# Two graph layers on 8192 nodes: another order of the block work beside the first two rows

**Trace summary.** How to read it: one execution, slowest core, us unless ns; L and a number is a source line. 1 busy time by engine, 2 the same in 40 slices (tenths; PEclk the granted TensorE clock), 3 DMA queues, 4 the chain that set the end, 5 groups by cost and what they waited for, 6 DMA issues and landing times.

```text
span 1463.8 us, 25214 instructions
## 1 busy us (share of the span) xinstructions
PE 1409.9 (96%) x9728; PEld 689.2 (47%) x9728; DVE 871.7 (60%) x1568; ACT 843.8 (58%) x1537; POOL 313.4 (21%) x728
## 2 busy tenths in 40 slices
PE   5999999999999999999999999999999999999993
PEld 4444345555454545444444444444444444444441
DVE  4777767666575756565555646455454554445477
ACT  3888877766675646464645546445454444444277
POOL 5344333303030303030210303003011030030057
PEclk8999999999999999999999999999999999999997
DMA  9555677879696969697776878678787687877793
GB/s 311 200 213 212 231 264 262 330 267 359 233 379 244 362 229 372 236 352 260 319 286 264 334 287 349 240 290 325 295 327 284 267 316 280 311 297 287 269 421 123
DMA packets 61998, 420.31 MB, mean 287 GB/s; under 512 B 7090, under 2 KB 11379, under 8 KB 11509
## 3 DMA queue, kind: packets, MB, share of 16 engines
q1 hardware_dynamic: 61878, 418.69, 74.6%
HBM read 416.57 MB, written 2.10 MB: 286 GB/s over the span
## 4 chain that ended last, share of the span: by engine, by line
PE 85%; issue 4%; DVE 4%; POOLq 3%; ACT 2%; POOL 2%; DMA 0%; SPq 0%; DVEq 0%
PE bank L395 27%; PE bank L423 14%; PE bank L409 14%; PE bank L333 14%; PE bank L336 14%; POOLq L937 3%; POOL one_and_x L1027 1%; DVE h L846 1%; ACT bank L598 1%; PE bank L435 1%; DVE neighbour_t L784 0%; PE bank L454 0%; PE bank L447 0%; DVE q_row_swapped L855 0%; DVE x_of_row L856 0%
## 5 line engine op out<-in xcount | busy, mean ns | idle before, releaser
L598 ACT ACTIVATE bank<-bank,score_constants 128x512 f32<-128x512 f32 x1024 | 709.9, 750 | 532.9 <-PE bank L336 531.2
L708 DVE TENSOR_TENSOR product<-bank,adjacency_ring 128x512 f32<-128x512 f32 x1024 | 664.4, 688 | 267.9 <-ACT bank L598 266.4
L395 PE MATMUL bank<-product,h 128*64 128x512 f32 x2048 | 488.5, 593 | 0.0
L333 PE MATMUL bank<-q_stack,k_stack 128*64 128x512 f16 x2048 | 418.6, 382 | 10.2 <-DVE product L708 9.7
L336 PE MATMUL bank<-q_row_swapped,k_stack 128*64 128x512 f16 x2048 | 417.4, 381 | 0.0
L423 PE MATMUL bank<-adjacency_ring,one_and_x 128*64 128x512 f32 x1096 | 259.0, 592 | 0.0
L395 PEld LDWEIGHTS bank<-product,h 128*64 128x64 f32 x2048 | 168.2, 137 | 170.0 <-issue 136.8
L784 DVE TENSOR_TENSOR neighbour_t<-bank,neighbour_t 128x512 f32<-128x512 f32 x130 | 89.5, 690 | 264.0 <-PE bank L423 264.0
L409 PE MATMUL bank<-adjacency_ring,one_and_x 128*64 128x512 f32 x952 | 227.3, 592 | 0.0
L333 PEld LDWEIGHTS bank<-q_stack,k_stack 128*64 128x64 f16 x2048 | 140.6, 110 | 142.1 <-issue 53.1
L959 POOL TENSOR_TENSOR work_a<-support_nat 128x256 f32<-128x256 f32 x15 | 9.2, 612 | 873.1 <-ACT support_nat L557 873.1
(11 more groups left out here) (131 smaller groups left out, 625.4 us busy)
## 6 DMA issues: line engine op xcount, KB each, us to landing
adjacency_ring<-adj_sq SPq DMA_DIRECT2D x393, 1024.0 KB, 6.9
x_of_row<-x_nat SPq DMA_DIRECT2D x16, 128.0 KB, 4.7
x<-product SPq DMA_DIRECT2D x16, 128.0 KB, 2.1
neighbour_t<-x_t SPq DMA_DIRECT2D x1, 1560.0 KB
neighbour_t<-x_t SPq DMA_DIRECT2D x2, 260.0 KB
w_rows_sb<-w_rows SPq DMA_DIRECT2D x1, 193.0 KB, 13.2
w_folded<-wqk_t SPq DMA_DIRECT2D x1, 32.5 KB
w_folded<-w_t SPq DMA_DIRECT2D x1, 16.2 KB
```

The costliest lines, as they stand in the source:

```text
L333: pe.matmul(to[o:o + D, :], kst[:, c + o:c + o + D], q1[:, i * S:(i + 1) * S], start=True, stop=False)
L395: mm = pe.matmul(sup_bank(s)[o:o + D, :], h[:, j * T + t, :], prod[s % 2][:, t, :], start=first and t < 2, stop=last and t >= 2)
L598: act.activation(of[:, :], of[:, :], ACT.Sigmoid, bias=cst[:, 6:7], scale=cst[:, 5:6]).then_inc(att_ready[t], 1)
L708: dve.tensor_tensor(prod[s % 2][:, t, :], score_bank(s, t)[:, :], ring[:, slot(n), t, :], ALU.mult)\
```

**Starting point.**

| what | value |
|---|---|
| time, median of 3 runs | 1464.74 us (1464.38 to 1464.75) |
| the profiled execution: its own time, its span | 1465.59 us, 1463.8 us |
| granted TensorE clock, mean | 0.987 |
| PE (TensorE matmul) busy | 1409.9 us, 96% |
| DVE (VectorE) busy | 871.7 us, 60% |
| ACT (ScalarE) busy | 843.8 us, 58% |
| POOL (GpSimd) busy | 313.4 us, 21% |

**Computes.**

```python
def lorentz_linear(x, W, b, scale):
    h = x @ W.T + b
    time = sigmoid(h[:, :1]) * exp(scale) + 1.1
    xn = h[:, 1:]
    s = (time * time - 1.0) / clip(sum(xn * xn, -1), 1e-8)
    return concat([time, xn * sqrt(s)], -1)

h = lorentz_linear(x, W, b, scale)
q = lorentz_linear(h, Wq, bq, scale_q)
k = lorentz_linear(h, Wk, bk, scale_k)
att = adj * sigmoid((2 + 2 * (qm @ k.T)) / att_scale + att_bias)   # qm: q with its column 0 negated
support = att @ h                    # then normed, added to x, layer norm: x1
# second layer: relu(concat([x1, (adj @ x1 + x1) / deg]) @ W + b), normed, added to x1, layer norm
```

**Change tried.** It moves pieces of the block work to other places in the four lists; no piece is added or taken out, and every piece keeps its operands. On TensorE linear_qk(3) goes ahead of step 0, turn_h stands in even columns and linear_h in odd ones, both in row 0's step ahead of the support, while turn_qk and linear_qk stay behind the fourth score. On ScalarE square_h moves into row 0's step of odd columns. On VectorE ratio_qk goes to the end of row 1's step, half a period ahead of its scale_qk; ratio_h and scale_h share row 0's step of odd columns; the constants come behind ratio_h(1). On GpSimd factor_h goes ahead of low.

```diff
--- before.py
+++ after.py
@@ -481,7 +481,7 @@
             linear_qk(2)
             turn_qk(0)
             turn_qk(1)
-            turn_h(2)
+            linear_qk(3)
             for s in range(BOTH):
                 p, r = divmod(s, 2)
                 if r == 0:
@@ -492,20 +492,18 @@
                     if s >= 1:
                         pe.wait_ge(prod_ready[t + 1], s)
                     score(s, t)
-                if s == 0:
-                    linear_qk(3)
-                else:
+                if r == 0 and p % 2 == 0 and p // 2 + 2 < NCH:
+                    turn_h(p // 2 + 2)
+                if r == 0 and p % 2 == 1 and (p + 5) // 2 < NCH:
+                    linear_h((p + 5) // 2)
+                if s >= 1:
                     support(s - 1)
                 pe.wait_ge(prod_ready[0], s + 1)
                 score(s, T - 1)
                 if r == 0 and p + 2 < NB:
                     turn_qk(p + 2)
-                if r == 0 and p % 2 == 0 and p // 2 + 3 < NCH:
-                    linear_h(p // 2 + 3)
                 if r == 1 and p + 4 < NB:
                     linear_qk(p + 4)
-                if r == 1 and p % 2 == 1 and (p + 5) // 2 < NCH:
-                    turn_h((p + 5) // 2)
             for s in range(BOTH, STEPS):
                 scores(s)
                 support(s - 1)
@@ -644,28 +642,29 @@
             square_qk(1)
             rows_h(1)
             high(0)
-            square_h(2)
             high(1)
             square_qk(2)
+            square_h(2)
             stack(0)
             stack(1)
             high(2)
+            square_qk(3)
             for s in range(BOTH):
                 p, r = divmod(s, 2)
                 attention(s, (0, 1))
-                if r == 0 and p % 2 == 0 and p // 2 + 2 < NCH:
+                if r == 0 and p % 2 == 0 and 2 <= p and p // 2 + 2 < NCH:
                     rows_h(p // 2 + 2)
-                if r == 1 and 1 <= p < NB - 3:
+                if r == 0 and p % 2 == 1 and (p + 5) // 2 < NCH:
+                    square_h((p + 5) // 2)
+                if s == 2:
+                    stack(2)
+                if r == 1 and p + 3 < NB:
                     high(p + 3)
-                if r == 1 and p % 2 == 0 and p // 2 + 3 < NCH:
-                    square_h(p // 2 + 3)
                 attention(s, (2, 3))
-                if r == 0 and p + 2 < NB:
+                if s == 0:
+                    rows_h(2)
+                if r == 0 and 1 <= p < NB - 2:
                     stack(p + 2)
-                if s == 0:
-                    square_qk(3)
-                if s == 1:
-                    high(3)
                 if r == 1 and p + 4 < NB:
                     square_qk(p + 4)
             save_support(0)
@@ -733,6 +732,7 @@
                         .then_inc(m["tables_ready"], 1)
 
             def ratio_h(n):
+                dve.wait_ge(m["exps_ready"], 1)
                 dve.wait_ge(m["sig_h_ready"], n + 1)
                 if n >= 1:
                     dve.wait_ge(m["factor_h_ready"], n)
@@ -862,37 +862,34 @@
                 dve.tensor_tensor(out_tiles(g), y_rows[:, tiles(g), :], over(rstd[:, 1, :], g), ALU.mult)\
                     .then_inc(m["out_ready"], 1)
 
-            constants()
             ratio_h(0)
             scale_h(0)
             ratio_h(1)
+            constants()
             scale_h(1)
             ratio_qk(0)
             ratio_qk(1)
             scale_qk(0)
             scale_qk(1)
+            ratio_qk(2)
+            swap_queries(0)
             ratio_h(2)
-            swap_queries(0)
-            ratio_qk(2)
-            scale_h(2)
             scale_qk(2)
             swap_queries(1)
+            scale_h(2)
+            ratio_qk(3)
             for s in range(BOTH):
                 p, r = divmod(s, 2)
                 product(s, (0, 1))
-                if r == 0 and 1 <= p < NB - 3:
-                    ratio_qk(p + 3)
-                if s == 1:
-                    scale_qk(3)
-                if r == 1 and p % 2 == 1 and (p + 5) // 2 < NCH:
+                if r == 0 and p % 2 == 1 and (p + 5) // 2 < NCH:
+                    ratio_h((p + 5) // 2)
+                product(s, (2, 3))
+                if r == 0 and p + 3 < NB:
+                    scale_qk(p + 3)
+                if r == 0 and p % 2 == 1 and (p + 5) // 2 < NCH:
                     scale_h((p + 5) // 2)
-                product(s, (2, 3))
-                if s == 0:
-                    ratio_qk(3)
-                if r == 0 and 1 <= p < NB - 3:
-                    scale_qk(p + 3)
-                if r == 1 and p % 2 == 0 and p // 2 + 3 < NCH:
-                    ratio_h(p // 2 + 3)
+                if r == 1 and p + 4 < NB:
+                    ratio_qk(p + 4)
                 if s == BOTH - 2:
                     swap_queries(2)
             for s in range(BOTH, STEPS):
@@ -1053,17 +1050,17 @@
             times_qk(1)
             factor_qk(1)
             low(0)
-            factor_h(2)
             low(1)
             times_qk(2)
             factor_qk(2)
+            factor_h(2)
             low(2)
-            for p in range(NB - 3):
-                times_qk(p + 3)
-                factor_qk(p + 3)
-                low(p + 3)
-                if p % 2 == 0 and p // 2 + 3 < NCH:
-                    factor_h(p // 2 + 3)
+            for j in range(3, NB):
+                times_qk(j)
+                factor_qk(j)
+                if j % 2 == 0 and j // 2 + 1 < NCH:
+                    factor_h(j // 2 + 1)
+                low(j)
 
 
             pool.wait_ge(m["stacks_a"], NB)
```

**Estimate beforehand.** TensorE was taken to bound nearly all of the kernel. Steady part 4.3 us plus start 2.7 us made 7.0 us, of which 6.7 were kept: 1458.0 us, range 1453.0 to 1464.0.

**Effect.** Run time went down by 0.83%.

| | before | after |
|---|---|---|
| time, median of 4 runs | 1464.74 us (1464.38 to 1465.32) | 1453.13 us (1452.98 to 1453.64) |
| span of the profiled execution | 1463.8 us | 1451.2 us |
| PE busy | 1409.9 us, 96% | 1405.7 us, 97% |

The change made the kernel 11.6 us faster by the medians (a ratio of 0.9921); the ratio on record is 0.9917, 95% interval 0.9906 to 0.9929. The forecast was 1458.0 us, a gain of 6.7 us: right direction, too small by two fifths. The traced execution of before took 1465.59 us, 0.9 us more than its median, so the spans differ by 12.6 us and not by 11.6.

A forecast was written before the change was run, and what follows sets the result against it.

The forecast's parts named there:

- The steady part: Repeats of 20.33 us: most of TensorE's 1.07 us product wait goes, about five periods, 5.4 us, 4.3 counted.
- The discount for ScalarE and VectorE being near their limits: Repeating block work: only 4.3 of 5.4 us counted, these engines being busy 7.88 and 8.47 us of 10.
- what is won stays to the end: After step 31: TensorE has no idle time and no added work, so the 7.0 us won stays.
- The start: First steps: 1.66 us of wait plus 0.46, and something for scores in the slow stretch, together about 2.7 us.
- the wait of 1.66 us for scale_qk(3): TensorE at the start: should vanish with linear_qk(3), its square and ratio ahead of step 0; 1.66 us.
- the slower matmuls behind it: After that wait, at the lower clock: eight support matmuls took 2.34 us against 1.88; 0.46 plus something for scores.
- the small gain ahead of the first score: Very start: constants behind ratio_h(1) give some 0.3 us, given back by the wait for linear_qk(3).
- The way to the other side: VectorE's fuller steps each delay a product 0.8 us: five periods cost 8 us against 2.7, 1470 us; slower 0.14.

The follow-up runs named there:

- start alone: The kernel before with the new order up to step 1 and early pieces of blocks 2, 3 and h chunk 2, on all four engines: 1460.08 us.
- steps alone: The changed kernel with the prologue, step 0 and early pieces of blocks 2, 3 and h chunk 2 ordered as before: 1461.42 us.
- block 3 late: The changed kernel with square_qk(3), ratio_qk(3), scale_qk(3) and high(3) as late as before, TensorE's order as changed: 1456.86 us.

**Why the forecast was right in direction and too small in size.**

**The main cause.** Work that feeds later blocks no longer holds up the products that TensorE waits for. TensorE's matmuls stood idle 1.07 us in each repeat of 20.33 us in the steady part, and now 0.04 us in each repeat of 19.18 us; in the first steps they had longer waits, which are gone, and with them a stretch at the lower clock. Of 12.6 us of span, 7.1 are won by support 3 (the support matmuls of step 3) and 5.5 in the rest of rows 0 and 1. Of the 7.1 us, 2.5 are matmuls that ran faster and the rest is idle time.

**The steady part: mechanism right, size a little low.** The forecast was that the one wait of 1.07 us in each repeat, for a product queued behind ratio_qk, would mostly go, and it counted 4.3 of 5.4 us. That wait went, the repeat fell by 1.15 us to 19.18 us, and 5.5 us were won. The discount for ScalarE and VectorE being near their limits wasn't needed: ScalarE went to 9.25 us of 10, and TensorE's matmuls waited for neither. The new order needs ratio_qk where it is now: with ratio_qk alone back in the step of its scale, the repeat was 21.12 us and the kernel 10.1 to 10.8 us slower than the changed one. That is longer than before the change, very likely because ratio_h and scale_h now share that step. So it doesn't say what ratio_qk's move would give alone; that was not run.

The forecast hardly looked at scale_qk, which between 60 and 140 us stood 6.9 us for GpSimd's power, against ratio_qk's 1.9 us. Both waits are gone, but the trace shows no cost of the larger one to TensorE, whose matmuls had no other idle time in the steady part than the waits behind ratio_qk. How much of the 1.07 us was ratio_qk's wait of 0.47 us, how much its own work and how much that of ratio_h one step earlier, no run separates.

The forecast also said that what is won stays to the end. It does: before, TensorE was busy without a gap from 200 to 1200 us, and the lead of 12.58 us at support 31 became 12.6 us of span.

**The start: the term that was mis-sized.** The forecast took 2.7 us, all of it in step 1: the wait of 1.66 us for scale_qk(3) and the slower matmuls behind it. By support 3 it measured 7.1 us. Two steps of the forecast failed.

The first is the sentence that the small gain ahead of the first score would be given back by the wait for linear_qk(3), which set everything ahead of the first support to nothing. It measured 3.7 us (support 0 at 39.83 and not at 43.51 us), of which 1.0 us is linear_h(3), moved behind support 0 and no gain. That leaves 2.7 us, in two parts:

- The first score came 1.45 us earlier: 0.2 us by an earlier landing of weights, 0.6 us by the constants, to which the forecast gave 0.3 us, and 0.7 us by the order behind them. The power of chunk 2 of h no longer stands ahead of block 1's low part and block 2 on GpSimd. With that chain put back first, support 0 came 2.8 us later and the kernel took 2.0 to 2.7 us more. The wait in front of linear_qk(3) was there, 2.09 us, as feared, but that in front of turn_qk(1) fell from 3.05 to 1.49 us, and turn_h(2)'s wait of 1.17 us was gone. With the constants alone put back first, the times could not tell the two kernels apart.
- Between first score and support 0 another 1.2 us went, linear_h(3) aside. The kernel before held two sigmoids of step 0 behind rows_h(2), which waited 1.59 us for a matmul behind the third score. VectorE stood 2.94 us for that, but TensorE only 0.43 us. Most of the rest is the clock: the piece between third and fourth score (linear_qk(3), now turn_h(2)) took 1.46 us before and 0.88 us after, and either takes 0.88 us in the steady part. The forecast looked at neither. No run moved rows_h(2) alone.

The second is step 1 itself. Its wait of 1.66 us is real and went, but from support 0 to support 3 the gain is 3.4 us, and 4.3 us with linear_h(3) set aside, against 2.7. The forecast left out another wait of 0.76 us, for a product, at the head of the step, and left about 0.6 us for the six scores at the lower clock, where they cost 1.3 us (0.43 us and not 0.22 us each). With the chain of block 3 alone put back late, the kernel took 3.0 to 3.7 us more, and 3.5 us more again in one of four executions.

**Taken apart, the change gives less.** The start alone gained 5.3 us and the steps alone 4.0, against 11.6 together. With the old start, linear_h(3) in front of support 1 and linear_qk(4) run at the lower clock behind the wait, and support 3 comes 1.2 us later than before; with the old steps, step 2 waits 1.08 us for a product.

**The way to the other side** was that VectorE's fuller steps would each hold a product 0.8 us. It didn't occur: between 60 and 140 us TensorE's matmuls have no wait in the profile. It is what happens when ratio_qk goes into those fuller steps: eight waits for a product, 6.5 us.

**The clock.** The slow matmuls of the first steps are at 1.2 GHz, the lower of two levels. Eight support matmuls took 2.34 us, the first of them still at that level (the granted clock from 49 to 52 us is 0.56). They follow waits of 0.76 and 1.66 us; with these gone the eight took 1.89 us at 2.4 GHz (a clock of 1.00 from 39.83 to 54.82 us). The Trainium skill, "TensorE: Matmul & The Clock Gate", Part 1, states that the number of matmuls at the lower level at a kernel's start differs between runs of one kernel. The traces here agree: with the same TensorE list and the same three last waits ahead of the first score (1.51, 1.49 and 2.09 us), turn_h(2) took 1.05 us in the changed kernel and 1.95 us in the kernel with block 3 late.

**What to carry to other kernels.**

- In a pipeline of in-order engines, keep a producer's two halves (here the ratio and the scale that needs another engine's power) as far apart as the schedule allows, with urgent work between them, and spread such halves over the steps. A wait or a heap of work in front of a queued product is paid by the engine that bounds the kernel once it outgrows the slack: here 1.07 us in each repeat.
- Before sizing a reordering, ask each helper engine what it waits for, in the first iterations as well as in the steady part, and then look for the same time among the bounding engine's idle stretches. VectorE stood 8.8 us in 80 for GpSimd, but TensorE's matmuls were idle for 4.3. Add the matmuls at the lower clock behind a wait. Here the start, 7.1 of 12.6 us, held more than the steady part.
- Moving work out of the bounding engine's critical stretch is no gain if its partner on another engine then lands in front of urgent work; move and judge the pair. With turn_h moved behind the fourth score and rows_h to the end of its step, the kernel took 1454.78 us, 0.9 to 1.7 us more than the changed one, as rows_h held back a sigmoid and VectorE stood 1.66 us for it.

**What the runs showed of the hardware.**

- The same work does not reach the higher clock at the same moment in every execution. In the changed kernel and in the one with block 3 late TensorE has the same list and the same three last waits ahead of the first score (1.51, 1.49 and 2.09 us). Yet turn_h(2), at 36.32 and 36.48 us, took 1.05 us in one and 1.95 us in the other, and support 0 came at 39.83 and 41.21 us.
- Four executions of the kernel with block 3 late split into one at a mean clock of 0.986 (1460.29 us) and three at 0.993 (1456.4 to 1456.9 us), 3.5 us apart. Only the first was traced; it has waits of 1.01 and 1.67 us in one step. The changed kernel, without these waits, stayed within 0.7 us over four executions at 0.990 to 0.994.
- The granted clock, of a short window or as a mean, doesn't always show the slow stretch. In the run of the start alone the clock row of 30 to 40 us says 1.00, while linear_qk(3), at 31.84 us, took 1.98 us against 1.05 us for linear_qk(4) later. Two executions of the changed kernel took 1452.98 us each, at means of 0.990 and 0.994. The length of equal matmuls is the safer reading.
- GpSimd's power over 128x8 f32 values took 1.64 to 1.67 us in nearly every case; its multiply and add of the same size took 0.20 to 0.24 us.
